# A graph network's second layer: links of each group's chain one step further apart, and one-hots weighed on ScalarE

## The chip, the cores and the metric

The kernel runs on one core of a Trainium2 chip. Five engines work side by side: TensorE (PE), VectorE (DVE), ScalarE (ACT), GpSimd (POOL) and SyncE (SP, which issues DMAs here). Each takes its own instructions in order and waits for others by semaphores. The metric is the device time of one execution in microseconds (us), the median of several runs.

## The reference

Four graph layers run one after the other over 3125 nodes of 128 features and 53125 edges sorted by target node. Only layer 2 is touched. For each of four relations r it computes, per edge,

```
rel_t = lrelu([x[src], x[tgt]] @ W_R[r] + b_R[r])
e     = lrelu([rel_t @ W_Q[r] + b_Q[r], rel_t @ W_K[r] + b_K[r]] @ a_w + a_b)
attn  = softmax of e over the edges of relation r that share a target
h     = h + segment_sum((rel_t @ W_V[r] + b_V[r]) * attn, tgt)
```

and then `x = layernorm(x + elu(h))`. Each edge counts for its own type alone, so one row per edge is enough: `x[src] @ W_R` of its type, plus `x[tgt] @ W_R` of its type, through lrelu. The score is linear in that row, and so is V, which is applied after the sum.

## The kernel before

Two tables are made first in DRAM: `table2` with the source parts and `tableB` with the target parts. The edges then stand in items of 128 edges whose targets fall into one block of 32 nodes x 4 relations (128 rows). Four items (`G = 4`) are a group; there are 129 groups (`G5`), and 32 items (8 groups) are a chunk, of which there are 17 (`NCH2`).

One loop runs over the groups, written out on each engine as a loop over steps. The order of the calls in a step is the order of the work; nothing else schedules it. A group's chain has these links, with the lines of the profile:

- POOL gathers the 4 x 128 source rows into one of four buffers (`SL = 4`, L568); SP loads the four node blocks (L495) into one of three buffers `blocks`.
- ACT makes the turned one-hots of the edges' targets by a square and a relu (L745, L747) from node numbers that a DMA broadcasts (L738).
- PE multiplies one-hots and node blocks: the node parts of each edge (`node_parts`, L1081). DVE adds the gathered rows (L1754, `relation_rows`) and applies lrelu (L1756) into `rel5`.
- PE turns the four row tiles (`turn_relation_rows`, L1089), ACT copies them out of PSUM (L755), PE takes the scores from them (`relation_scores`, L1098).
- When a chunk's eight groups have scores, a scan over targets follows in six visits of DVE, one a step (L1710 to L1728), with one piece of PE's work in five of them (L1008, L1009, L1013, L1018, L1103, L1107) and exponentials on ACT (L764, L765). It gives a weight per edge, `weight5`.
- 13 steps (`LAG`) after its rows, the group is summed: DVE compares node numbers and multiplies by the weights in one instruction per item (`weighted_onehots`, L1764), PE multiplies these one-hots and the rows (`scatter_relations`, L1113, the "scatter"), and DVE adds the four products to the sums in SBUF (`add_relations`, L1746). The products have one place in PSUM, so a scatter waits until the group before has been added.

A step of PE is: piece, node parts of the next group, turn, scatter, scores. A step of DVE is: visit, add, rows, one-hots. After the last group has entered, the loop goes on until the last sums are added (the drain).

Of the kernel before, what the change touches and what calls it, by code (L numbers as in the profile page):

```python
# [26 lines left out]
def gnn_stack(nc, t, out, layers=4):  # L27
# [14 lines left out]
    G = 4  # L42
# [46 lines left out]
    with ExitStack() as ctx:  # L89
# [62 lines left out]
        LAG2 = 16  # L152
# [3 lines left out]
        blocks = pool_rows[:, LAG2 * G * R1W + SL * G * D:LAG2 * G * R1W + SL * G * D + 3 * G * D].rearrange("p (b g d) -> p b g d", b=3, g=G)  # L156
# [6 lines left out]
        relT5 = gathered[:, RW:RW + 2 * G * P].rearrange("p (b f) -> p b f", b=2)  # L163
        relb = gathered[:, 0:2 * 2 * G * P].rearrange("p (n f) -> p n f", n=2)
# [127 lines left out]
        s_blk = [sem(f"node_blocks_in{n}") for n in range(3)]  # L292
# [4 lines left out]
        s_relTc = sem("turned_relation_rows_copied")  # L297
        s_oh5 = sem("weighted_onehots")
# [93 lines left out]
        with nc.Block() as block:  # L392

            @block.sync
            def _(sp):
# [65 lines left out]
                if layers > 2:  # L461
# [28 lines left out]
                    for g in range(G5):  # L490
                        u = node_tiles(mybir.EngineType.SP, tab2, g * G, NV2)
                        if g >= 3:
                            sp.wait_ge(s_z, g - 2)
                        for k in range(G):
                            sp.dma_start(blocks[:, g % 3, k, :], node_blocks[bass.ds(u[k], 1), :, :].rearrange("o p d -> (o p) d")).then_inc(s_blk[g % 3], 16)  # L495
# [80 lines left out]
            def _(act):  # L576
# [151 lines left out]
                if layers > 2:  # L728
# [21 lines left out]

                    def copy_turned_rows(g):
# [20 lines left out]
                    for step in range(G5 + LAG):  # L772
                        if step + 2 < G5:
                            turned_relations(step + 2)
                        if step < G5:
                            copy_turned_rows(step)
                        if step % (CH // G) == CH // G - 1 and step // (CH // G) < NCH2:
                            starts_of_items(step // (CH // G))
                        if step >= LAG - 1 and (step - LAG + 1) % (CH // G) == 0 and (step - LAG + 1) // (CH // G) < NCH2:
                            relation_exponentials((step - LAG + 1) // (CH // G))  # L780
# [36 lines left out]
            def _(pe):  # L817
# [253 lines left out]
                if layers > 2:  # L1071
# [3 lines left out]
                    def node_parts(g):  # L1075
                        pe.wait_ge(s_hot, 2 * (NG4 + g) + 2)
                        pe.wait_ge(s_blk[g % 3], (g // 3 + 1) * 16 * G)
                        if g >= 2:
                            pe.wait_ge(s_zadd, g - 1)
                        for k in range(G):  # L1080
                            mm = pe.matmul(four(2 + g % 2)[:, k, :], onehT[:, g % SL, k, :], blocks[:, g % 3, k, :], start=True, stop=True)  # L1081
# [38 lines left out]
                    for step in range(G5 + LAG):  # L1120
                        c, k = divmod(step - CH // G, CH // G)
# [764 lines left out]
```

## Time and profile before

| | us |
|---|---|
| median of 3 runs | 3121.59 |
| lowest and highest | 3118.3, 3122.36 |
| the profiled execution's own time | 3115.26 |
| its span, first to last instruction | 3113.5 |
| PE busy | 1931.0 (62%) |
| DVE busy | 1745.3 (56%) |
| POOL busy | 1759.9 (57%) |
| ACT busy | 754.7 (24%) |

The shares are means over four layers with different limits, so only the stretch of the changed loop says what the change meets. Its groups enter until 2231 us, and its last sums are added at 2300 us. The granted clock of PE is in tenths of full speed on the page and as a share (0.50 or 1.00 at any instant) in the windows.

### The profile page before, as it was taken

How to read it: one execution, taken by the hardware profiler on the slowest of the kernel's cores; microseconds unless marked ns; L12 is line 12 of the kernel's file. 1: busy time of each engine (PE TensorE's matmuls, PEld its weight loads, DVE VectorE, ACT ScalarE, POOL GpSimd, SP SyncE). 2: the span in 40 equal slices, each digit the busy share in tenths (PEclk: the TensorE clock that was granted, in tenths of full speed). 3: DMA queues.
4: the chain of work that ended last, by engine and by line, in shares of the span. 5: the costliest groups of instructions: out<-in, count | busy, mean ns of one | idle time of the engine just before them, and what ended most of it. 6: DMA issues, size and time to landing. Idle time of an engine off the chain costs nothing.

```text
span 3113.5 us, 42371 instructions
## 1 busy us (share of the span) xinstructions
PE 1931.0 (62%) x9120; PEld 1681.5 (54%) x9121; DVE 1745.3 (56%) x5435; ACT 754.7 (24%) x2055; POOL 1759.9 (57%) x1781
## 2 busy tenths in 40 slices
PE   5564444648788775456778788888765544434462
PEld 3353333537777774424777787777653333333351
DVE  5665444616666668663676667666656433333335
ACT  2222222334443431213333333333112000000012
POOL 6777776077777770015766666666200377777720
PEclk7675555655555555777776766667668755555566
DMA  3222111143333331035444444444201321111200
GB/s 85 53 55 56 52 52 47 47 113 102 103 104 106 106 93 32 0 121 186 140 134 125 124 125 122 124 122 123 48 24 54 144 52 52 52 51 52 52 17 21
DMA packets 177367, 254.64 MB, mean 82 GB/s; under 512 B 41366, under 2 KB 121701, under 8 KB 177192
## 3 DMA queue, kind: packets, MB, share of 16 engines
q0 software_dynamic: 56448, 116.57, 14.7%
q1 hardware_dynamic: 102984, 72.11, 7.3%
q10 hardware_dynamic: 17760, 64.04, 6.3%
q8 instruction: 60, 0.98, 0.1%
q14 instruction: 115, 0.94, 0.1%
HBM read 221.49 MB, written 31.06 MB: 81 GB/s over the span
## 4 chain that ended last, share of the span: by engine, by line
PE 23%; POOL 18%; DVE 15%; issue 9%; DVEq 2%; ACT 1%; DMA 1%; ACTq 0%; POOLq 0%; SPq 0%
POOL gathered L543 13%; PE PS L1113 6%; PE PS L894 5%; POOL pool_rows L556 4%; PE PS L1081 3%; DVE wide L1746 3%; PE PS L1098 3%; PE PS L1089 2%; DVE oneh L1764 2%; DVE pool_rows L1754 2%; POOL pool_rows L568 1%; DVE pool_rows L1756 1%; PE PS L886 1%; PE PS L1040 1%; DVEq L1746 1%
## 5 line engine op out<-in xcount | busy, mean ns | idle before, releaser
L864 PE MATMUL PS<-gathered,oneh 128*128 x1792 | 445.1, 427 | 554.6 <-SPq L439 247.5
L864 PEld LDWEIGHTS PS<-gathered,oneh 128*128 128x128 f32 x1792 | 383.4, 316 | 618.1 <-issue 617.9
L568 POOL DMA_INDIRECT pool_rows<-table,item_i x516 | 523.8, 1015 | 323.5 <-DVE pool_rows L1754 135.9
L543 POOL DMA_INDIRECT gathered<-table,src_tiles x416 | 399.2, 960 | 374.0 <-SPq L433 247.5
L556 POOL DMA_INDIRECT pool_rows<-table,item_i x416 | 424.4, 1020 | 209.1 <-issue 125.3
L543 POOL DMA_INDIRECT gathered<-in_x_dram,item_i x416 | 398.0, 957 | 132.5 <-issue 124.9
L1356 DVE TENSOR_TENSOR pool_rows<-pool_rows,PS 128x128 f32 x448 | 128.5, 287 | 337.8 <-PE PS L864 289.8
L1040 PE MATMUL PS<-gathered,oneh 128*128 128x136 f32 x896 | 242.0, 451 | 68.4 <-issue 35.2
L1746 DVE TENSOR_TENSOR wide<-wide,PS 128x129 f32 x516 | 149.7, 290 | 196.8 <-PE PS L1113 130.1
L1040 PEld LDWEIGHTS PS<-gathered,oneh 128*128 128x128 f32 x896 | 207.9, 329 | 84.4 <-DVE gathered L1562 46.8
L1113 PE MATMUL PS<-pool_rows,oneh 128*128 128x129 f32 x1032 | 222.6, 382 | 46.6 <-DVE oneh L1764 46.2
L1113 PEld LDWEIGHTS PS<-pool_rows,oneh 128*128 128x128 f32 x1032 | 193.8, 280 | 76.9 <-DVE oneh L1764 76.4
L607 ACT ACTIVATE gathered<-gathered,tT 128x128 f32<-128x128 f32 x416 | 132.8, 390 | 392.2 <-DMA gathered<-in_x_dram,item_i 392.2
L1402 DVE TENSOR_TENSOR wide<-wide,PS 128x128 f32 x448 | 128.6, 287 | 174.1 <-PE PS L864 111.2
L1002 PEld LDWEIGHTS PS<-wide,gathered 128*128 128x128 f32 x896 | 205.4, 333 | 27.3 <-issue 27.3
L755 ACT COPY gathered<-PS 128x512 f32<-128x512 f32 x129 | 75.5, 585 | 554.3 <-PE PS L1089 523.7
L1002 PE MATMUL PS<-wide,gathered 128*128 x896 | 192.9, 339 | 26.0 <-ACT gathered L661 26.0
L1081 PE MATMUL PS<-pool_rows,gathered 128*128 128x128 f32 x1032 | 201.0, 356 | 4.2 <-DMA pool_rows<-tableB 4.2
L1098 PEld LDWEIGHTS PS<-u,gathered 128*128 128x128 f32 x1032 | 177.8, 259 | 13.5 <-ACT gathered L755 13.5
L1081 PEld LDWEIGHTS PS<-pool_rows,gathered 128*128 128x128 f32 x1032 | 177.5, 259 | 9.5 <-issue 9.1
L1089 PE MATMUL PS<-ident,pool_rows 128*128 128x128 f32 x516 | 119.5, 375 | 98.5 <-DVE pool_rows L1756 98.4
L1098 PE MATMUL PS<-u,gathered 128*128 128x4 f32 x1032 | 170.2, 288 | 8.8 <-ACT gathered L755 8.8
(346 smaller groups left out, 2904.7 us busy)
## 6 DMA issues: line engine op xcount, KB each, us to landing
gathered<-rel_rows ACTq DMA_DIRECT2D x121, 512.0 KB, 3.8
pool_rows<-tableB SPq DMA_DIRECT2D x516, 64.0 KB
pool_rows<-table,item_i POOLq DMA_INDIRECT x932, 2.6
table<-wide SPq DMA_DIRECT2D x26, 512.0 KB, 2.6
gathered<-in_x_dram,item_i POOLq DMA_INDIRECT x416, 2.5
table<-pool_rows SPq DMA_DIRECT2D x26, 256.0 KB, 2.1
tableB<-pool_rows SPq DMA_DIRECT2D x26, 256.0 KB, 2.3
gathered<-table,src_tiles POOLq DMA_INDIRECT x416, 2.5
```

Source lines behind the costliest of these rows:

```text
L543: pool.indirect_dma_start(slots[:, q % RT, :], None, table, bass.IndirectOffsetOnAxis(ap=index[:, q:q + 1], axis=0)).then_inc(s_tile[q // ...
L556: pool.indirect_dma_start(ring1[:, q % RT1 * W1C:(q % RT1 + 1) * W1C], None, table1, bass.IndirectOffsetOnAxis(ap=src_tiles[:, q:q + 1], a ...
L568: pool.indirect_dma_start(ring5[:, g % SL, k, :], None, table2, bass.IndirectOffsetOnAxis(ap=tab2["src4"][:, i:i + 1], axis=0)).then_inc(s ...
L864: mm = pe.matmul(sums_in(b, k, D), oneh[:, b, k, :], slots_flat[:, bass.ds(at[k] * D, D)], start=True, stop=True)
L894: mm = pe.matmul(to, lhs, rhs, start=n == 0, stop=n == len(pairs) - 1)
L1002: mm = pe.matmul(score_at(g * G + k), onehT[:, g % SL, k, :], ad[:, bass.ds(j[k], 1), :].rearrange("p o h -> p (o h)"), start=True, stop=True)
L1040: mm = pe.matmul(weighted_sums(g, k), oneh[:, g % SL, k, :], ring2[:, g % SL, k, :], start=True, stop=True)
L1081: mm = pe.matmul(four(2 + g % 2)[:, k, :], onehT[:, g % SL, k, :], blocks[:, g % 3, k, :], start=True, stop=True)
L1089: mm = pe.transpose(four(4 + g % 2)[:, k, :], rel5[:, g % LAG2, k, 0:D], ident[:, :])
L1098: mm = pe.matmul(SCORES5[:, i * R:(i + 1) * R], relT5[:, g % 2, k * P:(k + 1) * P], u4[:, 0, :], start=True, stop=True)
L1113: mm = pe.matmul(relation_sums(k), oneh[:, g % SL, k, :], rel5[:, g % LAG2, k, :], start=True, stop=True)
L1746: dve.tensor_tensor(a, a, relation_sums(k), ALU.add).then_inc(s_acc, 1)
```

## The change

The order of the calls in a step and the distances between the links change on four engines, in layer 2 alone:

- PE's step becomes: scatter, piece, node parts of the next group, turn of the group before (was: of this group), scores of the group before that. The scatter is 16 steps behind (`LAG5`), not 13.
- DVE's step becomes: visit, rows, add, one-hots. The visits come two steps later in relation to the groups.
- The one-hots are split. DVE builds the four of a group by one comparison (`onehots_of_relations`), and ACT multiplies each by its weights in place (`weigh_onehots`), four instructions a group, after the copy of the turned rows.
- `rel5` holds rows of 18 groups (was 16), `blocks` has two buffers (was three) and lies elsewhere, and the edge weights of a chunk wait until the one-hots of an earlier chunk have been weighed.

```diff
-                        if g >= 3:
-                            sp.wait_ge(s_z, g - 2)
+                        if g >= 2:
+                            sp.wait_ge(s_z, g - 1)
...
+                    def weigh_onehots(g):
+                        c = NCH + g * G // CH
+                        if g % (CH // G) == 0:
+                            act.wait_ge(*visit(c, 7))
+                        act.wait_ge(s_ohb5, g + 1)
+                        for k in range(G):
+                            i = g * G + k
+                            ins = act.mul(oneh[:, g % SL, k, :], oneh[:, g % SL, k, :], weight5[:, c % 2, i % CH:i % CH + 1])
+                        ins.then_inc(s_oh5, 1)
...
-                    for step in range(G5 + LAG):
+                    for step in range(G5 + LAG5):
                         if step + 2 < G5:
                             turned_relations(step + 2)
-                        if step < G5:
-                            copy_turned_rows(step)
...
+                        if 1 <= step <= G5:
+                            copy_turned_rows(step - 1)
+                        if 0 <= step - LAG5 + 1 < G5:
+                            weigh_onehots(step - LAG5 + 1)
...
-                    for step in range(G5 + LAG):
-                        c, k = divmod(step - CH // G, CH // G)
+                    for step in range(G5 + LAG5):
+                        if step >= LAG5:
+                            scatter_relations(step - LAG5)
+                        c, k = divmod(step - CH // G - 2, CH // G)
                         if 0 <= c < NCH2 and k < len(pieces) and pieces[k]:
                             pieces[k](NCH + c)
                         if step + 1 < G5:
                             node_parts(step + 1)
-                        if step < G5:
-                            turn_relation_rows(step)
-                        if step >= LAG:
-                            scatter_relations(step - LAG)
-                        if step < G5:
-                            relation_scores(step)
+                        if 1 <= step <= G5:
+                            turn_relation_rows(step - 1)
+                        if 2 <= step <= G5 + 1:
+                            relation_scores(step - 2)
...
-                    def weighted_onehots(g):
-                        c = NCH + g * G // CH
+                    def onehots_of_relations(g):
                         if g >= SL:
                             dve.wait_ge(s_scat5, g - SL + 1)
-                        for k in range(G):
-                            i = g * G + k
-                            ins = dve.tensor_scalar(oneh[:, g % SL, k, :], iota[:, 0:P], tab2["rel"][:, i:i + 1], weight5[:, c % 2, i % CH:i % CH + 1],
-                                                    ALU.is_equal, ALU.mult)
-                        ins.then_inc(s_oh5, 1)
+                        dve.tensor_tensor(oneh[:, g % SL, :, :], iota[:, 0:P].unsqueeze(1).to_broadcast([P, G, P]),
+                                          tab2["rel"][:, g * G:(g + 1) * G].unsqueeze(2).to_broadcast([P, G, P]), ALU.is_equal).then_inc(s_ohb5, 1)
...
-                    for step in range(G5 + LAG + 1):
+                    for step in range(G5 + LAG5):
...
-                        if step > LAG:
-                            add_relations(step - LAG - 1)
                         if step < G5:
                             relation_rows(step)
-                        if 0 <= step - LAG < G5:
-                            weighted_onehots(step - LAG)
+                        if step >= LAG5:
+                            add_relations(step - LAG5)
+                        if 0 <= step - LAG5 + 2 < G5:
+                            onehots_of_relations(step - LAG5 + 2)
```

PE in the loop's middle, kernel before, one step without a scan piece: node parts (L1081), turn (L1089), scatter (L1113), scores (L1098); in brackets the semaphores that the first matmul of four waits for.

```order
L1081 MATMUL PS<-pool_rows,gathered 128x128 [waits edge_parts_joined,node_blocks_in1,broadcast_onehot_steps]
L1081 MATMUL PS<-pool_rows,gathered 128x128 x3
L1089 MATMUL PS<-ident,pool_rows 128x128 [waits turned_relation_rows_copied,relation_rows]
L1089 MATMUL PS<-ident,pool_rows 128x128 x3
L1113 MATMUL PS<-pool_rows,oneh 128x129 [waits sums_added,weighted_onehots]
L1113 MATMUL PS<-pool_rows,oneh 128x129 x3
L1098 MATMUL PS<-u4,gathered 128x4 [waits turned_relation_rows_copied]
L1098 MATMUL PS<-u4,gathered 128x4 x3
```

The same place with the change, where the lines are L1127 scatter, L1095 node parts, L1103 turn, L1112 scores.

```order
L1127 MATMUL PS<-pool_rows,oneh 128x129 [waits sums_added,weighted_onehots]
L1127 MATMUL PS<-pool_rows,oneh 128x129 x3
L1095 MATMUL PS<-gathered 128x128 [waits edge_parts_joined,node_blocks_in1,broadcast_onehot_steps]
L1095 MATMUL PS<-gathered 128x128 x3
L1103 MATMUL PS<-ident,pool_rows 128x128 [waits turned_relation_rows_copied,relation_rows]
L1103 MATMUL PS<-ident,pool_rows 128x128 x3
L1112 MATMUL PS<-u4,gathered 128x4 [waits turned_relation_rows_copied]
L1112 MATMUL PS<-u4,gathered 128x4 x3
```

The scatter has moved from the third place to the first of a step. It waits for `weighted_onehots` as before; what raises that semaphore has changed, as ACT's rows show. Two buffers of node blocks take turns where there were three.

ACT, kernel before, from one copy of the turned rows (L755) to the next: turned one-hots (L745, L747) and a broadcast of node numbers (L738) between them. The copy waits for PE's turn.

```order
L755 COPY gathered<-PS 128x512 [waits group_scores,relation_rows_turned]
L745 ACTIVATE gathered<-gathered,minus_p 128x512 [waits node_parts_in_edges,edge_nodes_broadcast0]
L747 ACTIVATE gathered<-gathered,ones_col 128x512 [waits broadcast_onehot_steps]
L738 DMA gathered<-rel_rows2 128x1024
L755 COPY gathered<-PS 128x512 [waits group_scores,relation_rows_turned]
```

The same place with the change: the copy is L766, and L759 is the multiplication of a group's one-hots by the weights.

```order
L766 COPY gathered<-PS 128x512 [waits group_scores,relation_rows_turned]
L759 ACTIVATE oneh<-oneh,score_w 128x128 [waits relation_onehots]
L759 ACTIVATE oneh<-oneh,score_w 128x128 x3
L746 ACTIVATE gathered<-gathered,minus_p 128x512 [waits node_parts_in_edges,edge_nodes_broadcast1]
L748 ACTIVATE gathered<-gathered,ones_col 128x512 [waits broadcast_onehot_steps]
L739 DMA gathered<-rel_rows2 128x1024
L766 COPY gathered<-PS 128x512 [waits group_scores,relation_rows_turned]
```

Behind each copy stand four multiplications now. They wait for DVE's comparison by their own semaphore, and for PE's turn by standing behind the copy.

## Rows read from the trace of the kernel before

**Rows 1.** Timeline of DVE: start us, length us, engine, line, tiles [idle before <-releaser].
```profile
1471.81 0.68 DVE L1754 TENSOR_TENSOR pool_rows<-PS,pool_rows 128x512 f32<-128x512 f32 x1
...
1486.96 0.69 DVE L1754 TENSOR_TENSOR pool_rows<-PS,pool_rows 128x512 f32<-128x512 f32 x1 [2.23 <-DMA pool_rows<-table,item_i]
...
1492.27 0.69 DVE L1754 TENSOR_TENSOR pool_rows<-PS,pool_rows 128x512 f32<-128x512 f32 x1 [3.69 <-DMA pool_rows<-table,item_i]
...
2230.07 0.68 DVE L1754 TENSOR_TENSOR pool_rows<-PS,pool_rows 128x512 f32<-128x512 f32 x1
```

**Rows 2.** Windows: stretch, length, busy us (instructions) of PE, PEld, DVE, ACT, POOL; PEclk, DMA share, GB/s.
```profile
1485.00:1500.00 15.00, 13.14 (x57) 12.24 (x58) 5.25 (x12) 6.86 (x11) 11.35 (x13) 0.50 0.48 134
1500.00:1550.00 50.00, 38.32 (x246) 34.13 (x245) 35.38 (x114) 16.62 (x29) 37.97 (x40) 0.84 0.50 148
1600.00:2200.00 600.00, 496.36 (x2763) 457.24 (x2763) 404.62 (x1284) 186.66 (x318) 385.33 (x377) 0.70 0.42 124
```

**Rows 3.** Windows, two short stretches, one at each clock level.
```profile
1823.00:1830.00 7.00, 7.00 (x33) 6.66 (x34) 5.85 (x22) 2.15 (x4) 4.82 (x5) 0.50 0.39 124
1810.10:1820.20 10.10, 6.54 (x54) 5.83 (x52) 5.82 (x19) 3.69 (x7) 6.39 (x7) 1.00 0.51 153
```

**Rows 4.** Timeline of PE at a granted clock of 0.50, one step and the next scatter.
```profile
1822.73 2.09 PE L1113 MATMUL PS<-pool_rows,oneh 128*128 128x129 f32 x8
1824.62 1.71 PE L1098 MATMUL PS<-u,gathered 128*128 128x4 f32 x8
1826.25 0.48 PE L1013 MATMUL PS<-stg,score_w 128*4 128x96 f32 x2
1826.67 2.08 PE L1081 MATMUL PS<-pool_rows,gathered 128*128 128x128 f32 x8
1828.54 1.06 PE L1089 MATMUL PS<-ident,pool_rows 128*128 128x128 f32 x4
1829.39 1.60 PE L1113 MATMUL PS<-pool_rows,oneh 128*128 128x129 f32 x8
```

**Rows 5.** Timeline of PE at a granted clock of 1.00.
```profile
1814.03 0.66 PE L1089 MATMUL PS<-ident,pool_rows 128*128 128x128 f32 x4 [1.33 <-DVE pool_rows L1756]
1815.06 1.16 PE L1113 MATMUL PS<-pool_rows,oneh 128*128 128x129 f32 x8 [0.37 <-DVE oneh L1764]
1816.06 0.95 PE L1098 MATMUL PS<-u,gathered 128*128 128x4 f32 x8
```

**Rows 6.** Waits, 1600 to 2200 us: engine, tile, line <- releaser: us, times, longest.
```profile
DVE wide L1746 <- PE PS L1113: 89.5, 70, 2.3
...
DVE score_w L1710 <- PE PS L1098: 35.4, 12, 3.7
```

**Rows 7.** Waits of SyncE's queue, 1600 to 2200 us.
```profile
SPq L495 <- PE PS L1081: 364.3, 94, 7.5
```

**Rows 8.** Timeline of DVE, the four one-hots of a group.
```profile
1827.80 1.11 DVE L1764 TENSOR_SCALAR oneh<-iota,item_f,score_w 128x128 f32<-128x128 f32 x4
```

**Rows 9.** Groups of instructions by line and shape, whole span: busy us, mean ns.
```profile
L1383 DVE TENSOR_TENSOR oneh<-iota,item_f 128x512 f32<-128x512 f32 x224 | 146.9, 686 | 5.6 <-issue 5.6
```

**Rows 10.** Timeline of ACT: four multiplications in layer 0; a copy and its successor.
```profile
300.55 1.28 ACT L607 ACTIVATE gathered<-gathered,tT 128x128 f32<-128x128 f32 x4 [3.71 <-DMA gathered<-in_x_dram,item_i]
...
1829.63 0.58 ACT L755 COPY gathered<-PS 128x512 f32<-128x512 f32 x1 [4.81 <-PE PS L1089]
1830.12 0.72 ACT L745 ACTIVATE gathered<-gathered,minus_p 128x512 f32<-128x512 f32 x1
```

**Rows 11.** Timeline of PE in the drain, two scatters.
```profile
2252.17 2.09 PE L1113 MATMUL PS<-pool_rows,oneh 128*128 128x129 f32 x8 [2.81 <-DVE oneh L1764]
...
2257.07 2.09 PE L1113 MATMUL PS<-pool_rows,oneh 128*128 128x129 f32 x8 [2.30 <-DVE oneh L1764]
```

More of the change, by code:

```diff
@@ L163, in gnn_stack @@
         relT5 = gathered[:, RW:RW + 2 * G * P].rearrange("p (b f) -> p b f", b=2)
+        blocks = gathered[:, RW + 2 * G * P:RW + 4 * G * P].rearrange("p (b g d) -> p b g d", b=2, g=G)
         relb = gathered[:, 0:2 * 2 * G * P].rearrange("p (n f) -> p n f", n=2)
@@ L291, in gnn_stack @@
         s_zero = sem("relation_sums_zeroed")
-        s_blk = [sem(f"node_blocks_in{n}") for n in range(3)]
+        s_blk = [sem(f"node_blocks_in{n}") for n in range(2)]
         s_z = sem("node_parts_in_edges")
@@ L491, in _ @@
                         u = node_tiles(mybir.EngineType.SP, tab2, g * G, NV2)
[L492 to L493 removed]
+                        if g >= 2:
+                            sp.wait_ge(s_z, g - 1)
                         for k in range(G):
[L495 removed]
+                            sp.dma_start(blocks[:, g % 2, k, :], node_blocks[bass.ds(u[k], 1), :, :].rearrange("o p d -> (o p) d")).then_inc(s_blk[g % 2], 16)
                 if layers > 3:
@@ L771, in _ @@
                         turned_relations(g)
-                    for step in range(G5 + LAG):
+                    for step in range(G5 + LAG5):
                         if step + 2 < G5:
                             turned_relations(step + 2)
-                        if step < G5:
-                            copy_turned_rows(step)
[L777 to L780, printed above, removed]
+                        if 1 <= step <= G5:
[3 more added lines that the diff above has]
+                        c, k = divmod(step - CH // G - 2, CH // G)
+                        if k == CH // G - 1 and 0 <= c + 1 < NCH2:
+                            starts_of_items(c + 1)
+                        if k == 4 and 0 <= c < NCH2:
+                            relation_exponentials(c)
                     with act.Fori(0, NJ // 2) as it:
@@ L1080, in node_parts @@
                         for k in range(G):
-                            mm = pe.matmul(four(2 + g % 2)[:, k, :], onehT[:, g % SL, k, :], blocks[:, g % 3, k, :], start=True, stop=True)
+                            mm = pe.matmul(four(2 + g % 2)[:, k, :], onehT[:, g % SL, k, :], blocks[:, g % 2, k, :], start=True, stop=True)
                         mm.then_inc(s_z, 1)
@@ L1119, in _ @@
                     node_parts(0)
-                    for step in range(G5 + LAG):
-                        c, k = divmod(step - CH // G, CH // G)
+                    for step in range(G5 + LAG5):
+                        if step >= LAG5:
+                            scatter_relations(step - LAG5)
+                        c, k = divmod(step - CH // G - 2, CH // G)
                         if 0 <= c < NCH2 and k < len(pieces) and pieces[k]:
```

10 lines of the change are left out of this document (6 added, 4 removed).

## The prediction

> **What bounds the kernel now.** I read the views in this order: the page for the place of the changed stage, a windows view for its clock, VectorE's (DVE's) timeline for its steps, the waits, and then TensorE's (PE's) timeline at each of its two clock levels.
>
> The change touches only the group loop of layer 2. Group 8's and group 128's row additions (L1754) start at 1471.81 and 2230.07 us [rows 1], so 120 steps take 758.3 us, 6.32 us each. The last 13 groups then drain without a new group entering.
>
> In 600 us of the loop's middle, all of one kind, PE is busy 83%, DVE 67%, and the mean granted clock is 0.70 [rows 2]. The clock has two levels, 1.2 and 2.4 GHz (0.50 and 1.00 in the rows), so 0.70 means 0.40 of the time at 2.4 GHz. The bound differs between the levels, and that is what the reader is to see.
>
> At 1.2 GHz PE works without a gap from 1823 to 1830 [rows 3]; start to start [rows 4], scatter L1113 takes 1.89 us to the next start, scores L1098 1.63, a scan piece 0.42, node parts L1081 1.87, turn L1089 0.85. That is 6.66 us with a piece and 6.24 without. Five of eight steps carry a piece, so 6.24 + 5/8 x 0.42 = 6.5 us. At this level PE itself is the bound.
>
> At 2.4 GHz, as from 1810.1 to 1820.2 [rows 3], the same scatter goes on after 1.00 us, and PE waits twice in a step for DVE: 1.33 us for the rows (L1756) and 0.37 us for the one-hots (L1764) [rows 5]. There the bound is a ring: DVE adds group g's sums, makes new rows, builds one-hots; PE scatters; DVE can add only then. DVE idles for just that scatter (89.5 us of the stretch) and for scores at a chunk's start (35.4) [rows 6]. How long a step is at 2.4 GHz follows from the mean: the stretch has 94 steps (SyncE waits once in each [rows 7]), 360 us at 6.5 are 55 of them, so 39 share 240 us: 6.2 us each.
>
> **The change, part by part.**
>
> The DVE ring is opened. The scatter is now first in a PE step and is added one DVE step part later (rows, then add), so it runs beside DVE's one-hots, scan visit and rows. DVE's own work sets a floor: (600 - 89.5 - 35.4)/94 = 5.05 us a step without those waits. Four one-hots of 1.11 us together [rows 8] become one broadcast comparison of 128x512, which L1383 does in 0.69 [rows 9]: 5.05 - 1.11 + 0.69 = 4.6 us.
>
> A new ring takes its place. ScalarE (ACT) now weighs the one-hots, and its program has turned one-hots, then the copy of the turned rows, then the weighing. The copy of step s waits for PE's turn of step s; the weighing stands behind it; and the first thing that PE does in step s+1 is the scatter that needs these weights. Only scores of step s lie beside it. The ring is scatter, node parts, turn, copy, four multiplications, scatter. The copy starts 0.03 us after the turn's end and lets the next ACT instruction begin 0.49 us after its own start, and four multiplications of this form (L607) take 1.28 [rows 10]; with two handovers, rounded up to 0.1 us together, the ACT part is 1.87 us.
> At 1.2 GHz the ring is 1.89 + 1.87 + 1.06 (the turn to its end [rows 4]) + 1.87 = 6.69, and with pieces, which stand inside the ring now, 6.95 us. PE alone would need 6.5, so the new wait costs 0.45 us.
> At 2.4 GHz it is 1.00 + 1.00 (node parts have as many matmuls as the scatter) + 0.66 + 1.87 = 4.5, with pieces about 4.7 us. DVE's floor is 4.6. GpSimd's gathers give a group every 5.31 us when DVE waits for nothing else (1486.96 to 1492.27, behind a DMA wait [rows 1]), but they may run up to four groups ahead and catch up in slow stretches. I take 5.0, between 4.6 and 5.31.
>
> A rule of the Trainium skill speaks against this move: "ScalarE: Activation LUTs", section "Rules for kernel authors", has multiplications on VectorE, not on ScalarE. The rows agree that the work grows: 1.11 us on one engine become 0.69 + 1.28 on two. By that rule alone the result is the slower rival below.
>
> The clock's share of 2.4 GHz is the term that no row of before gives for the new order. At 2.4 GHz the matmuls stand closer together (5.0 instead of 6.2 us a step), at 1.2 GHz further apart (6.95 instead of 6.5). The first favours the high level, the second the low one. From both sides: 0.50 was granted in 1485 to 1500, where PE waited for rows between bursts, and 0.84 (a share of 0.68) in 1500 to 1550 [rows 2]. I take the share that is nearest to this order's own stretch, 0.40, and keep 0 and 0.68 as ends.
>
> The sum. A step on the mean: 1/(0.40/5.0 + 0.60/6.95) = 6.01 us. Scatters begin at step 16 instead of 13, so steps 8 to 16 run at the gathers' 5.31 us: 42.5 us. Steps 16 to 128: 112 x 6.01 = 673. Together 715.6 against 758.3: 42.7 us less.
>
> The drain. Before, a step is 4.90 us: a scatter of 2.09, then DVE's four adds and, with PE waiting 2.81 us for them, the one-hots [rows 11]. The one-hots leave this ring, 4.90 - 1.11 = 3.8 us, but 16 groups drain instead of 13: 16 x 3.8 = 61 against 13 x 4.9 = 64. I take 2 us less.
>
> Costs set to nothing. Two node-block buffers instead of three: SyncE waits 364.3 us for PE in the 94 steps, 3.9 each [rows 7], so its part of a step, with the issue of four DMAs, is 2.5 us. A block then has two steps less the node parts, at least 8 us at 5.0 a step, to be issued and land; if that cover went, node parts would wait at the front of PE's queue, with turn and scores behind them. Room for rows of 18 groups and the moved buffer cost no instruction. The wait before the edge weights for one-hots that were weighed nine steps earlier is long met. ACT has the time: 187 us busy in 600 [rows 2], 1.28 us a step more is 307.
>
> So 45 us go. The profiled execution took 3115.3 us, 6.3 below the median of 3121.6; from the median the forecast is 3077 us.
>
> **The rivals.**
>
> A. The clock stays up. With the two DVE waits gone PE could hold 2.4 GHz. For it: from 1810.1 to 1820.2, at 2.4 GHz, PE was busy only 6.54 of 10.1 us before the clock fell [rows 3], and the waits for DVE are part of those gaps. Against: at 5.0 us a step PE has only 1.00 + 1.00 + 0.66 + 0.95 = 3.6 us of work [rows 5], so gaps remain. With a share of 0.68 a step is 1/(0.68/5.0 + 0.32/6.95) = 5.49 us, 112 steps are 615, and 103 us go: 3019 us. The Trainium skill's "TensorE: Matmul & The Clock Gate", section "HAM oscillation — how this bites in real kernels", makes waits between bursts of matmuls the cause of a clock that falls again and again; by that rule this is the case. The trace agrees only in part: from 1823 to 1830 the clock was 0.50 with PE busy all the time [rows 3].
>
> B. Slower: the weighing holds PE at 1.2 GHz. The place is the wait of the scatter for ACT's last multiplication, 0.45 us in every 1.2 GHz step. It thins the matmuls just where they should bring the clock back. It decides from a high share of 0.22 down, where the mean step is 6.41 us and 42.5 + 718 - 2 is the old time again. At a share of 0 the step is 6.95, 112 of them 778, and the kernel is 60 us slower: 3182; at 0.1 it is 31 us slower, 3153. For it: at 1485 to 1500 the clock stayed at 0.50 with PE 88% busy [rows 2]. Against: there no scatter ran, and the new order has scatter and node parts back to back.
>
> C. No change. The gain at 2.4 GHz and the loss at 1.2 GHz cancel at shares of 0.19 to 0.24: 3115 to 3128 us. It is also what would be seen if the ring were not opened, say because DVE still reaches the adds only when the scatter ends.
>
> D. The weighing is hidden. If the copy came early enough, 1.2 GHz steps would stay at 6.5: 1/(0.08 + 0.0923) = 5.80 us, 650 for the 112, and 68 us go: 3054. PE's queue order speaks against it.
>
> **How the numbers follow.** Forecast and D (a share of about 0.25 to 0.55): 0.52. A: 0.21. C: 0.10. B: 0.17. The measurement tells 0.2%, 6 us. So faster 0.73, the same 0.10, slower 0.17. The likeliest case's own range is shares of 0.3 to 0.5, steps of 6.22 to 5.82 us: 3100 to 3055. The range for 8 in 10 goes from a share of 0.6 (5.63 us, 87 us less: 3034) to just beyond 0.2 (6.45 us: 3126), so it reaches into A, takes in D and C and leaves the greater part of B out.
>
> **What would show it.** Right: in the middle of the loop L1113's successor waits for ACT's multiplication, about 0.4 us at 1.2 GHz; DVE no longer waits for that scatter but idles elsewhere; a step without a piece takes 6.7 us at 1.2 GHz and about 5 at 2.4; a drain step takes 3.8; no node parts wait for their blocks. Wrong: a granted clock in the loop's middle under 0.60 or over 0.80; 1.2 GHz steps over 7.2 us, which would mean that ACT's part is longer than 1.87; or node parts that wait for a DMA.

## The result and the profile after

| | us |
|---|---|
| before, in the same comparison | 3119.95 median (3112.16 to 3122.36) |
| with the change | 2996.48 median (2990.08 to 3014.98) |
| ratio | 0.9614, 95% interval 0.959 to 0.9638 |
| forecast, its range | 3077, 3034 to 3126 |

The kernel is 3.9% faster, and the forecast was wrong: the sign was right, but the gain is almost three times the predicted one, and the time lies below the range. The profiled execution spans 2988.3 us, 125 less than before. Ratios here and below compare fast runs alone; one run of experiment 8 below, 3017.12 us, was a slow one.

Three row additions of groups 8, 16 and 128 on DVE's timeline of the changed kernel (L1770 was L1754) answer to [rows 1].

```profile
1467.05 0.69 DVE L1770 TENSOR_TENSOR pool_rows<-PS,pool_rows 128x512 f32<-128x512 f32 x1 [3.80 <-DMA pool_rows<-table,item_i]
...
1508.20 0.69 DVE L1770 TENSOR_TENSOR pool_rows<-PS,pool_rows 128x512 f32<-128x512 f32 x1 [2.44 <-DMA pool_rows<-table,item_i]
...
2109.41 0.68 DVE L1770 TENSOR_TENSOR pool_rows<-PS,pool_rows 128x512 f32<-128x512 f32 x1
```

The 120 steps take 642.4 us (before 758.3). Steps 8 to 16 take 41.2, steps 16 to 128 take 601.2, or 5.37 each; 6.01 was predicted.

Windows of the changed kernel, which answer to [rows 2] and [rows 3]; the clock is the third number from the end.

```profile
1485.00:1500.00 15.00, 13.38 (x65) 13.27 (x65) 7.19 (x19) 5.33 (x9) 11.65 (x12) 0.54 0.48 137
1500.00:1550.00 50.00, 40.35 (x244) 38.96 (x245) 32.06 (x87) 27.51 (x64) 38.12 (x40) 0.76 0.48 139
1600.00:2090.00 490.00, 402.19 (x2686) 385.24 (x2687) 352.54 (x977) 288.24 (x673) 374.45 (x373) 0.83 0.51 149
1806.00:1816.00 10.00, 9.65 (x45) 9.32 (x45) 6.35 (x17) 3.66 (x11) 6.51 (x7) 0.50 0.43 123
1817.00:1826.40 9.40, 6.66 (x57) 6.49 (x57) 5.69 (x16) 6.91 (x18) 7.14 (x8) 1.00 0.56 170
```

In the middle the granted clock is 0.83 where it was 0.70, so 0.66 of the time is at 2.4 GHz and not 0.40 (0.64 over steps 16 to 128). The forecast's own limit for "wrong" was 0.80.

Timeline of PE across a rise of the clock: scatter L1127, node parts L1095, turn L1103, scores L1112.

```profile
1810.31 2.09 PE L1127 MATMUL PS<-pool_rows,oneh 128*128 128x129 f32 x8 [0.35 <-ACT oneh L759]
...
1817.62 1.16 PE L1127 MATMUL PS<-pool_rows,oneh 128*128 128x129 f32 x8 [0.84 <-ACT oneh L759]
...
1821.96 1.16 PE L1127 MATMUL PS<-pool_rows,oneh 128*128 128x129 f32 x8 [1.06 <-ACT oneh L759]
1822.95 1.06 PE L1095 MATMUL PS<-gathered 128*128 128x128 f32 x8
1823.85 0.60 PE L1103 MATMUL PS<-ident,pool_rows 128*128 128x128 f32 x4
1824.28 0.95 PE L1112 MATMUL PS<-u,gathered 128*128 128x4 f32 x8
1826.30 1.16 PE L1127 MATMUL PS<-pool_rows,oneh 128*128 128x129 f32 x8 [1.06 <-ACT oneh L759]
```

ACT in the same step, its copy and its four multiplications, which answer to [rows 10].

```profile
1824.48 0.58 ACT L766 COPY gathered<-PS 128x512 f32<-128x512 f32 x1 [1.21 <-PE PS L1103]
1824.96 1.28 ACT L759 ACTIVATE oneh<-oneh,score_w 128x128 f32<-128x128 f32 x4
```

The predicted ring can be walked here: scatter at 1821.96, turn's end at 1824.45, copy at 1824.48, multiplications until 1826.24, next scatter at 1826.30. A step without a piece is 4.34 us at 2.4 GHz, and PE stands 1.06 us of it waiting for ACT.

Waits of the changed kernel, 1520 to 2100 us (108 steps), as in [rows 6] and, for SyncE, [rows 7].

```profile
POOL pool_rows L569 <- issue: 130.2, 427, 0.3
...
PE PS L1127 <- ACT oneh L759: 102.9, 107, 1.1
DVE wide L1762 <- PE PS L1127: 73.3, 65, 2.7
DVE score_w L1741 <- ACT tT L776: 23.5, 13, 2.3
POOL pool_rows L569 <- DVE pool_rows L1770: 5.5, 11, 2.0
```

```profile
SPq L496 <- PE PS L1095: 308.2, 108, 4.9
```

PE waits for ACT 107 times in 108 steps. DVE still waits for the scatter in 65 of 108 steps: the scatter itself comes late, behind ACT. POOL has almost no wait left but its own gap of 0.3 us between two gathers; 427 such gaps are its whole idle time apart from 5.5 us. It had been waiting for DVE before, as this line of the kernel before shows (1520 to 2060 us); now it runs almost without pause.

```profile
POOL pool_rows L568 <- DVE pool_rows L1754: 103.5, 79, 4.3
```

Two scatters of the drain, which answer to [rows 11]: 3.94 us apart (before 4.90).

```profile
2125.38 2.06 PE L1127 MATMUL PS<-pool_rows,oneh 128*128 128x129 f32 x8 [1.24 <-DVE wide L1762]
...
2129.32 2.06 PE L1127 MATMUL PS<-pool_rows,oneh 128*128 128x129 f32 x8 [0.94 <-DVE wide L1762]
```

### The profile page after: what moved, and what is told of

It is laid out like the page before. It is cut to its first block, busy times and chain, and to the rows that moved or that the text cites. A ratio compares the mean times of both kernels' runs of the same rounds, so it can differ in the third digit from the quotient of the medians.

```text
span 2988.3 us, 42532 instructions
## 1 busy us (share of the span) xinstructions
PE 1830.2 (61%) x9120; PEld 1614.9 (54%) x9121; DVE 1689.0 (57%) x5048; ACT 906.4 (30%) x2571; POOL 1750.4 (59%) x1781
## 4 chain that ended last, share of the span: by engine, by line
PE 21%; POOL 21%; issue 11%; DVE 7%; ACT 5%; DVEq 1%; DMA 1%; ACTq 0%; POOLq 0%; SPq 0%
POOL gathered L544 13%; PE PS L908 6%; PE PS L1127 5%; PE PS L1095 5%; ACT oneh L759 4%; POOL pool_rows L557 4%; POOL pool_rows L569 4%; PE PS L1103 2%; PE PS L900 1%; DVE wide L1762 1%; PE PS L1054 1%; PE PS L1077 1%; DVE stg L1815 1%; DVE wide L1600 0%; DVE stats L1377 0%
## 5 line engine op out<-in xcount | busy, mean ns | idle before, releaser
L1127 PE MATMUL PS<-pool_rows,oneh 128*128 128x129 f32 x1032 | 181.6, 329 | 131.3 <-ACT oneh L759 108.8
L1127 PEld LDWEIGHTS PS<-pool_rows,oneh 128*128 128x128 f32 x1032 | 152.3, 226 | 144.3 <-ACT oneh L759 121.7
L1095 PE MATMUL PS<-gathered 128*128 128x128 f32 x1032 | 200.5, 357 | 16.3 <-DVE pool_rows L1770 9.8
L1016 PE MATMUL PS<-wide,gathered 128*128 x896 | 193.0, 339 | 25.0 <-ACT gathered L662 25.0
L1095 PEld LDWEIGHTS PS<-gathered 128*128 128x128 f32 x1032 | 180.6, 263 | 21.3 <-issue 15.8
L759 ACT ACTIVATE oneh<-oneh,score_w 128x128 f32<-128x128 f32 x516 | 164.7, 392 | 34.8 <-DVE oneh L1777 28.7
L820 ACT COPY stg<-X 128x128 f32 x26 | 7.7, 295 | 545.6 <-DVEq L1856 545.2
L766 ACT COPY gathered<-PS 128x512 f32<-128x512 f32 x129 | 75.5, 585 | 308.7 <-PE PS L1103 306.0
L1407 DVE TENSOR_SCALAR oneh<-iota,tT,minus_first 128x128 f32<-128x128 f32 x448 | 126.9, 363 | 62.9 <-issue 59.8
```

Source lines behind the costliest of these rows:

```text
L759: ins = act.mul(oneh[:, g % SL, k, :], oneh[:, g % SL, k, :], weight5[:, c % 2, i % CH:i % CH + 1])
L1016: mm = pe.matmul(score_at(g * G + k), onehT[:, g % SL, k, :], ad[:, bass.ds(j[k], 1), :].rearrange("p o h -> p (o h)"), start=True, stop=True)
L1127: mm = pe.matmul(relation_sums(k), oneh[:, g % SL, k, :], rel5[:, g % LAG2, k, :], start=True, stop=True)
```

## The experiments

"Step" is the mean of steps 16 to 128 on DVE's timeline, "clock" the mean granted clock from 1520 to 2060 us (to 1980 in the last row but one, whose loop ends earlier); a clock of 0.72 is 0.44 of the time at 2.4 GHz, one of 0.82 is 0.64. Each expectation names its own theories; their letters are not those of the prediction's rivals.

| kernel | median us | ratio to before, interval | step | clock |
|---|---|---|---|---|
| before | 3119.95 | 1 | 6.35 | 0.72 |
| the change | 2996.48 | 0.9614 (0.959 to 0.9638) | 5.37 | 0.82 |
| 1 order alone | 2978.38 | 0.9551 (0.9535 to 0.9567) | 5.16 | 0.81 |
| 2 split alone | 3087.0 | 0.9903 (0.9885 to 0.9921) | 6.18 | 0.72 |
| 3 weighing first | 2973.55 | 0.9538 (0.9522 to 0.9554) | 5.25 | 0.81 |
| 4 change, filled | 2977.66 | 0.9549 (0.9533 to 0.9565) | 5.26 | 0.96 |
| 5 longer ring | 3194.6 | 1.0245 (1.0217 to 1.0274) | 7.10 | 0.66 |
| 6 before, filled | 3088.94 | 0.99 (0.9875 to 0.9926) | 6.00 | 0.93 |
| 7 scatter third | 3180.05 | 1.0196 (1.0171 to 1.0221) | 6.83 | 0.71 |
| 8 three gathers | 2967.24 | 0.949 (0.9443 to 0.9538) | 5.71 | 0.75 |
| 9 longer ring, filled | 3007.89 | 0.9661 (0.9644 to 0.9679) | 5.51 | 0.95 |
| 10 weighing first, filled | 2976.68 | 0.9558 (0.9542 to 0.9574) | 5.22 | 0.94 |
| 11 the same, three gathers | 2876.08 | 0.9237 (0.9221 to 0.9253) | 4.53 | 1.00 |
| 12 scatter third, add later | 2985.5 | 0.9591 (0.957 to 0.9613) | 5.21 | 0.82 |

### 1 to 4: which part of the change does it

**1. The order alone**: the changed order, but one-hots weighed on DVE in four instructions as before.

```diff
-                        if 0 <= step - LAG5 + 1 < G5:
-                            weigh_onehots(step - LAG5 + 1)
...
-                        if 0 <= step - LAG5 + 2 < G5:
-                            onehots_of_relations(step - LAG5 + 2)
+                        if 0 <= step - LAG5 + 1 < G5:
+                            weighted_onehots(step - LAG5 + 1)
```

> The change without the split: the links stand as in the changed kernel, but DVE builds the weighted one-hots in one instruction per item as before, one step later, and ACT weighs nothing. Theory 1 (opened ring: the gain comes from the scatter running beside DVE's work, whoever weighs): PE no longer waits for ACT, DVE's own work is about 5.05 us a step, a 1.2 GHz step is 6.5 us; granted clock in the loop's middle 0.75 to 0.80 against 0.82 with the change; 3010 to 3040 us. Theory 2 (the split makes the gain: moving work off DVE is what counts): clock back at about 0.70 and 3080 to 3120 us.

Waits of experiment 1, 1520 to 2060 us (L1760 adds, L1125 scatter).

```profile
PE PS L1125 <- DVE oneh L1778: 67.7, 66, 2.4
DVE wide L1760 <- PE PS L1125: 15.5, 19, 1.8
```

It beats the whole change. Theory 1 has the mechanism, but its 3010 to 3040 us were too many, with a clock of 0.75 to 0.80 expected and 0.81 measured. DVE's wait for the scatter is nearly gone (15.5 us), so this order does open DVE's ring; in the change it hides behind ACT. Its drain is longer (80.9 us against 67.6, from group 128's rows to the last sum), because one-hots are back in that ring.

**2. The split alone**: order and distances of before, one-hots by one comparison on DVE and weighed on ACT, the scatter 14 steps behind to make room for ACT.

```diff
+                        if 0 <= step - LAG < G5:
+                            weigh_onehots(step - LAG)
...
-                        if step >= LAG:
-                            scatter_relations(step - LAG)
+                        if step >= LAG + 1:
+                            scatter_relations(step - LAG - 1)
...
-                        if 0 <= step - LAG < G5:
-                            weighted_onehots(step - LAG)
+                        if 0 <= step - LAG + 1 < G5:
+                            onehots_of_relations(step - LAG + 1)
```

> The kernel before with the split alone: DVE compares by group, ACT weighs after the copy, the scatter is one step later (14 behind) but stays third in PE's step, and rows still come after the add. The ring is then add, rows, turn, scatter, about 4.8 us at 2.4 GHz, with one-hots and visits beside turn and scatter; 6.5 us at 1.2 GHz. Theory 1 (any opening of the ring is enough): 3010 to 3050 us, clock 0.75 to 0.80. Theory 3 (the gain needs scatter and node parts back to back, that is, the new order of links): clock about 0.70 and 3060 to 3100 us.

Waits of experiment 2, 1520 to 2060 us (L1102 turn, L1126 scatter).

```profile
DVE wide L1761 <- PE PS L1126: 89.0, 58, 2.4
...
PE PS L1102 <- DVE pool_rows L1771: 78.0, 56, 2.4
```

It saves 1%; both waits of the old order stay, and so does the clock of 0.72. The figures are those of theory 3, but its reason, scatter and node parts back to back, falls with experiment 12. The order is the cause of the gain, and added to it the split costs 18 us.

**3. Weighing first**: the change with ACT's weighing ahead of its copy, so that it no longer waits for PE's turn.

```diff
-                        if 1 <= step <= G5:
-                            copy_turned_rows(step - 1)
                         if 0 <= step - LAG5 + 1 < G5:
                             weigh_onehots(step - LAG5 + 1)
+                        if 1 <= step <= G5:
+                            copy_turned_rows(step - 1)
```

> The changed kernel with ACT's weighing ahead of the copy in each step instead of behind it: the scatter's wait for ACT (1.06 us at 2.4 GHz, 0.35 at 1.2) should go. If that wait is what bounds the changed kernel: 1.2 GHz steps 6.2 without a piece, and the loop goes down to the gathers of GpSimd, 5.1 to 5.3 us a step against 5.37: 2975 to 2992 us. If the wait costs nothing because the gathers bound the loop already: within 5 us of the changed kernel. If the clock falls because PE then waits elsewhere in a lump: slower, 3000 to 3020.

DVE's waits in experiment 3, 1520 to 2060 us, and the longest of PE's.

```profile
DVE pool_rows L1770 <- issue: 27.3, 27, 3.4
DVE pool_rows L1770 <- PE PS L1095: 20.9, 9, 3.6
DVE pool_rows L1770 <- DMA pool_rows<-table,item_i: 20.8, 13, 4.2
DVE wide L1762 <- PE PS L1127: 12.8, 14, 2.2
```

```profile
PE PS L1127 <- DVE wide L1762: 61.7, 51, 4.4
```

PE's wait for ACT is gone, and this version is 23 us faster than the change, just under the expected range: the split's cost was that wait. Now DVE's rows wait for gathers, 20.8 us against 0.3 in the change.

**4. The change, filled**: four more matmuls of 128x128 on PE ahead of the scores, into columns of PSUM that nothing reads.

```diff
+                        for k in range(4):
+                            pe.matmul(PS[:, 7, 256:384], ident[:, :], iota[:, 0:P], start=True, stop=True)
```

> The changed kernel with four more 128x128 matmuls in each step, ahead of the scores, into a place of PSUM that nothing reads: they fill the scatter's wait at 2.4 GHz (0.5 of 1.06 us) and cost 0.6 us a step at 1.2 GHz (0.94 less the 0.35 of waiting). Theory F (the clock follows how densely the matmuls stand): granted clock in the loop's middle 0.90 or more against 0.82, and the time within 15 us of the changed kernel or below, 2975 to 3000. Theory R (the clock's share came with the new order for another cause and does not depend on filling): clock about 0.82, and 1/(0.64/4.8 + 0.36/7.4) = 5.5 us a step, 12 us or more slower, 3005 to 3025.

```profile
1520.00:2060.00 540.00, 476.55 (x3852) 457.03 (x3852) 397.29 (x1099) 325.81 (x761) 414.12 (x413) 0.96 0.53 152
```

```profile
PE PS L1129 <- ACT oneh L759: 10.2, 61, 0.2
```

```profile
POOL pool_rows L569 <- issue: 125.9, 413, 0.3
```

The window of experiment 4 (columns as above) shows the clock at 0.96 of full speed. Work that computes nothing makes the kernel 19 us faster, by filling PE's wait for ACT, of which 10.2 us are left. Yet the step stops at 5.26: experiments 1, 3 and 4 differ in clock and waits and end between 5.16 and 5.26, which points at POOL, where the gaps between gathers are the only wait.

### 5, 9 and 6: what the clock follows

**5. A longer ring**: each multiplication of ACT in two halves.

```diff
-                            ins = act.mul(oneh[:, g % SL, k, :], oneh[:, g % SL, k, :], weight5[:, c % 2, i % CH:i % CH + 1])
+                            for h in range(0, P, 64):
+                                ins = act.mul(oneh[:, g % SL, k, h:h + 64], oneh[:, g % SL, k, h:h + 64], weight5[:, c % 2, i % CH:i % CH + 1])
```

> The changed kernel with each of ACT's multiplications in two halves of 64 columns: eight instructions a group for four, the same products. I estimate 0.6 us more in ACT's part of the ring, so at either clock level PE should wait 0.6 us longer before the scatter. Steps of the changed kernel: about 4.8 us at 2.4 GHz, 6.85 at 1.2, share 0.645, mean 5.37. Theory D (the share of 2.4 GHz follows how closely PE's work stands, as the filled kernel suggests): the share falls to about 0.45, 1/(0.45/5.4 + 0.55/7.45) = 6.36 us a step, 3107 us. Theory R (the share comes from the new order and stays): 1/(0.645/5.4 + 0.355/7.45) = 5.98 a step, 3065 us. Theory G (the gathers set the changed kernel's step and the ring lies beside them): half of the 0.6 or less, 2996 to 3030 us.

**9. The same, filled**: experiment 5 with the four added matmuls of experiment 4.

> The kernel with halved multiplications (ACT's eight took 2.02 us there for 1.28, and the loop 7.10 us a step at a share of 0.304) with four more matmuls of 128x128 on PE ahead of the scores, beside the copy and the weighing, so that they lie in PE's wait of 1.8 us. Theory D (the 0.74 us in the ring cost the most by way of the clock): the share rises to 0.7 or more, a step is about 5.4 us at 2.4 GHz and 7.8 at 1.2, 5.6 to 6.0 on the mean, 3015 to 3060 us, over 130 us less by added work. Theory L (the longer ring itself is the price, whatever the clock): 6.8 us a step or more, 3150 us or more.

ACT's eight halves, the window and PE's wait (us in all, times, longest) in experiment 5; then window and wait in experiment 9.

```profile
1810.44 2.02 ACT L760 ACTIVATE oneh<-oneh,score_w 128x64 f32<-128x64 f32 x8
```

```profile
1520.00:2060.00 540.00, 425.38 (x2242) 409.39 (x2243) 296.79 (x816) 297.41 (x867) 319.49 (x315) 0.66 0.37 113
```

```profile
PE PS L1128 <- ACT oneh L760: 115.4, 77, 1.8
```

```profile
1520.00:2060.00 540.00, 458.41 (x3642) 442.94 (x3641) 376.41 (x1040) 378.25 (x1105) 398.97 (x400) 0.95 0.50 145
```

```profile
PE PS L1130 <- ACT oneh L760: 81.6, 97, 0.9
```

The ring is 0.74 us longer (2.02 for 1.28), the step 1.73: slower than before, and worse than any theory said (3107 at most). The clock fell from 0.82 to 0.66. With PE's wait half filled by added matmuls the same ring of ACT runs at 0.95 and 5.51 us a step: 187 us less for more work, 7 us below the range of theory D. So of the 1.73 us most was lost clock and not waiting. My estimate for experiment 5 missed by taking 0.6 us for the halves and a share of 0.45, where 0.32 was left; with 0.74 and 0.32 its formula still gives only 6.8 us of the 7.10.

**6. Before, filled**: the same four matmuls in the kernel before.

> The kernel before with four more matmuls of 128x128 a step on PE, ahead of the scores, into columns of PSUM that nothing reads; the results stay the same. They cost PE about 0.44 us a step at 2.4 GHz and 0.9 at 1.2 GHz, where PE is this kernel's bound. Theory D (the share of 2.4 GHz follows how closely PE's work stands, whatever the order): the share rises from 0.42 to 0.6 or more, a step is 1/(0.6/6.3 + 0.4/7.4) = 6.7 us or less, at most 40 us slower than before, and below 6.2 if the share reaches 0.9. Theory R (the new order is what raises the share): the share stays near 0.40 and a step is 6.9 us, 65 us slower.

Window of experiment 6, and one step of its PE at 2.4 GHz (L1097 is the addition).

```profile
1520.00:2060.00 540.00, 449.45 (x3365) 409.24 (x3366) 385.09 (x1221) 179.00 (x304) 368.09 (x361) 0.93 0.44 133
```

```profile
1810.86 0.66 PE L1089 MATMUL PS<-ident,pool_rows 128*128 128x128 f32 x4 [0.39 <-DVE pool_rows L1758]
1811.88 1.16 PE L1115 MATMUL PS<-pool_rows,oneh 128*128 128x129 f32 x8 [0.37 <-DVE oneh L1766]
1812.88 1.05 PE L1097 MATMUL PS<-iota,ident 128*128 128x128 f32 x8
1813.77 0.95 PE L1100 MATMUL PS<-u,gathered 128*128 128x4 f32 x8
```

The added matmuls take 0.89 us to the next start, twice the 0.44 that I expected, and lie in PE's wait for rows: 0.39 is left of the 1.33 of [rows 5]. The clock rises from 0.72 to 0.93 in the old order, and the kernel gets 1% faster by added work. Theory D holds: it had a step below 6.2 us for a share of 0.9, and 6.00 came at a share of 0.86. Even a clock of 0.93 gives the old order, with the added work in it, 31 us where the change gives 123. In every pair run here (4, 6, 9 and 10 against the same kernel unfilled, 5 against the change) the clock rose when PE's waits were filled and fell when they were lengthened, in both orders. Taking a wait away is not the same as filling it: in experiment 3 PE waits for DVE's add instead (61.7 us in 540), and the clock stays at 0.81.

### 7 and 12: whether the scatter has to stand first

**7. Scatter third**: the change with the scatter back behind the turn.

```diff
-                        if step >= LAG5:
-                            scatter_relations(step - LAG5)
                         c, k = divmod(step - CH // G - 2, CH // G)
...
                             turn_relation_rows(step - 1)
+                        if step >= LAG5:
+                            scatter_relations(step - LAG5)
```

> The changed kernel with the scatter back in the third place of PE's step, behind node parts and turn; all distances between links stay as changed. ACT's weighing then has PE's piece, node parts and turn beside it. Theory D (the gain is that DVE's and ACT's parts no longer stop PE, wherever the scatter stands): PE's wait for ACT goes, the sums are added later but one step is slack enough: 5.2 to 5.3 us a step, 2970 to 2985 us. Theory R (the scatter at the front, back to back with node parts, is what the clock needs): a share near 0.40 and 5.9 us a step or more, 3050 us or more.

**12. Scatter third, add later**: experiment 7, with DVE adding the group before.

```diff
-                        if step >= LAG5:
-                            add_relations(step - LAG5)
+                        if step > LAG5:
+                            add_relations(step - LAG5 - 1)
```

> The kernel with the scatter in third place (6.83 us a step, 3180 us), with DVE's add one step later, of the scatter that PE did in the step before. Theory V (there DVE's add waited for the scatter behind node parts and turn, the next scan visit stood behind that add, and PE's piece waited for the visit at the head of its next step, so a step ran through both engines): all three waits go, PE waits for nobody but DVE's rows, 5.2 to 5.5 us a step, 2970 to 3000 us. Theory R (the scatter must stand ahead of the node parts for the clock): the waits change but the share stays near 0.43 and the loop over 6 us, 3080 us or more.

Experiment 7: a scatter and the next step's first piece on PE, then DVE's add between them, then waits from 1520 to 2060 us; and last DVE's wait for the scatter in experiment 12.

```profile
1804.75 1.21 PE L1127 MATMUL PS<-pool_rows,oneh 128*128 128x129 f32 x8
...
1809.43 1.01 PE L1032 MATMUL PS<-ones_col,stg 4*128 4x1 f32 x4 [2.68 <-DVE stg L1538]
```

```profile
1806.10 1.59 DVE L1762 TENSOR_TENSOR wide<-wide,PS 128x129 f32 x4 [3.22 <-PE PS L1127]
```

```profile
DVE wide L1762 <- PE PS L1127: 193.0, 59, 4.5
...
PE PS L1022 <- DVE score_w L1730: 33.3, 10, 3.7
```

```profile
DVE wide L1762 <- PE PS L1127: 6.2, 8, 1.3
```

Experiment 7 is 2% slower than before. The first theory, D, falls; the second one's figures hold (a clock of 0.71, 6.83 us a step), but its reason doesn't, as experiment 12 shows. DVE's add waits 3.22 us for the late scatter; the next scan visit stands behind that add on DVE; and PE's piece, at the head of its next step, waits 2.68 us for the visit. The step runs through both engines in turn. Adding one step later takes the add out of that round: 193.0 us of waiting become 6.2, the step 5.21 and the clock 0.82, with the scatter still third. So a place at the front is not what the clock needs; in this loop it is enough that each engine waits only for what the other did a step ago.

### 8, 10 and 11: the floor

**8. Three gathers**: the change without the gather of every fourth item's source rows, so those rows are left out of the sums.

```diff
-                        for k in range(G):
+                        for k in range(G - 1):
...
-                        dve.wait_ge(s_rows[g % SL], (g // SL + 1) * 16 * G)
+                        dve.wait_ge(s_rows[g % SL], (g // SL + 1) * 16 * (G - 1))
```

> The changed kernel with three gathers of source rows a group for four: the rows of every fourth item are left out, all else runs as it is. Theory G (POOL's gathers, some 5.2 us a group, already hold the changed kernel's loop): the loop falls below 5.1 us a step and more than 30 us go, to 2965 or less; in the drain nothing changes. Theory K (the ring through ACT and the clock hold the loop, and the gathers only nearly reach it): 5.3 us a step, steps 8 to 16 shorter by up to 5 us, 2985 to 2996 us.

Its four times lie between 2945.16 and 3017.12 us, and the profile is of the longest, so the loop's 5.71 us decides nothing. In that profile group 16's rows start 20.4 us earlier than in the change: ahead of step 16 the gathers rule, as DVE's waits for them at 1467.05 and 1508.20 above say. The other three times, 2945.16 to 2974.23 us, are 22 to 51 us below the change, which leaves the loop somewhere between 2 and 31 us: inconclusive.

**10. Weighing first, filled** (experiments 3 and 4 together), and **11. the same with three gathers**.

> Weighing ahead of the copy on ACT, and four more matmuls on PE ahead of the scores. Theory G (with the ring opened and the clock up, POOL's gathers are the floor, about 1.0 us each and 0.3 us to the next, 5.2 us for four): 5.15 to 5.26 us a step, 2962 to 2980 us, DVE's rows wait for gathers, POOL for nothing but its own issue. Theory K (DVE's own work of about 4.6 us is the floor): under 5.0 us, below 2950.

> The same with three gathers a group for four; the rows of every fourth item are left out. Theory G: the floor falls to the next one, DVE's 4.6 us or PE's own work at 2.4 GHz (4.5 to 4.9 us with pieces and the four added matmuls), so 4.6 to 4.9 us a step, 40 to 75 us less than with four gathers, of which about 20 come ahead of step 16. Theory K: a loop within 0.1 us a step of the one with four gathers, only the 20 us ahead of step 16.

POOL's waits in experiment 10; then the window and POOL's waits in experiment 11.

```profile
POOL pool_rows L569 <- issue: 126.0, 413, 0.3
```

```profile
1520.00:1980.00 460.00, 442.25 (x3822) 429.00 (x3820) 387.54 (x1083) 323.04 (x756) 311.77 (x308) 1.00 0.55 162
```

```profile
POOL pool_rows L569 <- DVE pool_rows L1772: 75.0, 64, 2.2
POOL pool_rows L569 <- issue: 74.4, 244, 0.3
```

With four gathers POOL is busy 413.5 of 540 us and spends the other 126.0 in its gaps: no pause, 5.22 us a step. With three, POOL waits for DVE, PE's clock is full all the time, and the step falls to 4.53; 100 us go, 19 of them ahead of step 16, more than the 75 that the theory had at most. What sets the 4.53 us was not tested; PE is busy 442 of 460 us there. Experiments 1, 3, 4, 10 and 12 thus all end near one floor, four gathers of about 1.0 us and their gaps. At that floor the clock buys nothing: experiment 10 has 0.94 where experiment 3 has 0.81, and is 3 us slower. Among the kernels that compute everything, experiment 3 has the lowest median, with 10, 4 and 1 within 5 us of it.

## Why the prediction was wrong

**The step that failed** is the clock's share, "I take the share that is nearest to this order's own stretch, 0.40": it became 0.64. With 0.64 in the prediction's own formula, 1/(0.64/5.0 + 0.36/6.95) is 5.56 us for 6.01, 50 of the 72 us by which steps 16 to 128 fell short of the forecast. The share was taken from a stretch of the old order, as though it belonged to the loop. Experiments 4, 5, 6 and 9 show that it goes with PE's waits at 2.4 GHz, which the change altered: 1.33 + 0.37 us [rows 5] became one of 1.06. The prediction did say that closer matmuls at 2.4 GHz favour the high level, weighed this against wider ones at 1.2 GHz, and called it even. Rival A, with 0.68, 5.49 us and 3019, named the mechanism and came nearest; that its share was so close is partly luck, for the 0.68 came from 50 us at the start of the old order.

The section "HAM oscillation — how this bites in real kernels" of the Trainium skill's page "TensorE: Matmul & The Clock Gate", which the prediction cited for that rival, makes waits between bursts the cause of a falling clock; its example is a loop that waits for DMA, longer than the waits of experiments 5 and 9. These agree in kind, with waits for ACT (a clock of 0.66 with waits of up to 1.8 us, 0.95 with up to 0.9). The stretch from 1823 to 1830 of before, with the low clock under an unbroken PE [rows 3], was no counter-instance: right behind that stretch the trace of before has the high level:

```profile
1830.60:1833.80 3.20, 2.80 (x24) 2.58 (x22) 2.01 (x6) 0.96 (x2) 1.54 (x2) 1.00 0.43 116
```

So an unbroken PE stood ahead of a rise, and the prediction had read it as the opposite.

**The 2.4 GHz step** was the second error: 5.0 was taken between 4.6 and 5.31, but the ring's own sum, 4.5, was the better number. In PE's timeline of the changed kernel 55 pairs of successive scatters lie wholly at 2.4 GHz, 4.49 us apart on the mean. The gathers could run ahead in the slow steps, so 5.31 did not bound a fast one; over the whole loop they nearly did. With 0.64 and 4.49 the formula gives 5.15 us, 46 us less again, and the measured 5.37 gives 24 of them back: the 53 pairs in which the clock turns are 6.31 us apart, and the formula has no term for such steps. The prediction's step lengths of the kernel before were off too: from 1600 to 2200 us the scatters wholly at 2.4 GHz are 5.53 us apart (7 pairs) and those wholly at 1.2 GHz 6.91 (37), where the prediction worked out 6.2 and 6.5.

**Point by point.** The new ring: right, with 1.28 us for the multiplications and 0.35 us of wait at 1.2 GHz (0.45 predicted); at 2.4 GHz it is 1.06. A 1.2 GHz step of 6.7 to 6.95: no step of the loop lies wholly at that level here, while the profile of experiment 8, with the same ring, has 11 pairs of successive scatters that do, 6.74 us apart on the mean. "DVE no longer waits for that scatter": wrong (73.3 us), since the scatter waits for ACT; it holds in experiments 1 and 3. Steps 8 to 16: 41.2 for 42.5. Drain: 2.8 us less for 2 predicted, 3.94 for 3.8 a step. Node blocks in two buffers: free, SyncE waits 2.9 us a step for PE, and no node part waits for a block. Group 8 also starts 4.8 us earlier, which was not foreseen.

Rival B named the right wait but not its size or place: it put it into the 1.2 GHz steps, where it is 0.35 us. The wait for ACT does thin PE's work, and 0.74 us more in the ring make the kernel slower than before (experiment 5). The rule that multiplications belong on VectorE (the Trainium skill, "ScalarE: Activation LUTs", section "Rules for kernel authors") points the right way here: with the new order, weighing on DVE is 18 us faster than the change (experiment 1). But the reason is the place in ACT's queue and not its speed: ahead of the copy, ACT's weighing costs nothing visible (experiment 3, 2973.55 us against 2978.38).

What stays open: why the clock falls at the moments it does in the change, where most spells of either level are short but one at 2.4 GHz lasts from 1816.1 to 1874.1 us, and why steps in which it turns are longer than the two levels' mean.

## What to carry to other kernels

When a change alters how long TensorE waits inside its fast steps, its clock is a result of the change: take the share of fast time from a trial and not from the old loop's mean, and take the fast step's length from the chain of waits itself. A wait that each step repeats can cost its length and the clock, so look first for one that a reordering on the other engine removes, as ACT's weighing ahead of its copy. When several versions end at one step length with different waits, look for the engine that has no waits left; once it set the step here, a faster clock was worth nothing.

## What the runs showed of the hardware

Added matmuls without use made three kernels faster, by 19, 31 and 187 us (experiments 4, 6 and 9): the granted clock went from 0.82 to 0.96, from 0.72 to 0.93 and from 0.66 to 0.95. A fourth, experiment 10 against 3, went from 0.81 to 0.94 and got 3 us slower, since the gathers held the step. Halving ACT's multiplications to 64 columns made four of 1.28 us into eight of 2.02, so 0.25 us each against 0.32. One gather of 128 rows occupies POOL for about 1.0 us and the next starts 0.3 us later: 5.2 us for four. In five kernels here (1, 3, 4, 10 and 12) the loop's step ended at 5.16 to 5.26 us, whatever the other engines did.
